# The last layer of the first expert network with its inner units stationary and its tokens' features moving

## The chip, the cores and the metric

The kernel runs on one core of a Trainium2 chip. The metric is the device time of one execution in microseconds (us). A core has five engines that run beside each other and meet at semaphores: TensorE (PE in the profile; its weight loads have a row of their own, PEld), VectorE (DVE), ScalarE (ACT), GpSimd (POOL) and SyncE (SP). TensorE reads two operands from the on-chip memory: one is loaded into the array ahead (the stationary one, a LDWEIGHTS in the trace), the other moves through it (MATMUL), one column after the other. It writes to PSUM, which has eight banks of 128 x 512 float32.

## The reference

There are 128 graphs of 128 tokens with 128 features each. Four layers follow one another, each added to its input:

```python
x = x + _L0_gnn_ref(_layernorm(x), adj, L0_gnn_W, L0_gnn_a)
x = x + _L0_ffn_ref(_layernorm(x), L0_ffn_router_w, ..., L0_ffn_W2, L0_ffn_b2)
x = x + _L1_gnn_ref(_layernorm(x), adj, L1_gnn_W, L1_gnn_a, L1_gnn_bias)
x = x + _L1_ffn_ref(_layernorm(x), L1_ffn_router_w1, ..., L1_ffn_expert_b3)
```

The change is in the second of them, the first expert network (`f0` in the kernel). A router picks one of 32 experts for each token; each expert has 32 inner units:

```python
idx = jnp.argmax(logits, axis=-1)
h = jax.nn.relu(jnp.einsum('nd,ndh->nh', xf, W1[idx]) + b1[idx])
out = jax.nn.relu(jnp.einsum('nh,nhd->nd', h, W2[idx]) + b2[idx])
```

## The kernel before

Graphs go in groups of four, so that a tile is 128 x 512: 128 features by 4 x 128 tokens, or the other way round. There are 32 groups. The work of a group is cut into pieces (`f0_down5`, `p0_flip`, ...), and each engine has a list of pieces written out by hand (`PE_ORDER`, `ACT_ORDER`, `DVE_ORDER`, `POOL_ORDER`, `SP_ORDER`) with a lag for each: in one pass of the loop the engine runs every piece once, each for the group that its lag says, so that a pass works on five groups at different depths. Engines run their lists strictly in order; a piece waits at semaphores for what it reads. Most passes run in a loop, those at both ends are written out.

The network `f0` computes all 32 experts' 1024 inner units, as eight chunks of 128. `f0_up0` to `f0_up7` multiply the normed features (features on partitions) by the first weights, with a bias matmul that also pushes the units of every expert not chosen far below zero. ScalarE's `f0_hi` pieces (L655) take the relu rounded to float32r, a float32 with fewer bits that TensorE takes in one pass; VectorE's `f0_lo` pieces (L1006) take what the rounding left. Both keep three buffers. `f0_down0` to `f0_down7` (in PE's list, three at the end of the previous layer's turn-back, then scattered between the last `up` pieces, and the last three at the head of the next pass) add `W2.T @ h` into one PSUM bank, `out_bank`: three float32r matmuls per chunk (`three`, L1091 to L1093: high weights by high units, high by low, low by high), each with 128 x 128 of weights stationary and 512 token columns moving. The result has features on partitions and tokens in columns. So three more steps turn it back: ScalarE's `t0_sum` (L662) takes its relu out of PSUM, TensorE's `t0_turn` (L1316) transposes its four graphs into `gate_bank`, and VectorE's `t0_add` (L1016) adds that to the held input and writes `x2`. Next in VectorE's list after `t0_add` is `f1_lo1_0` (L1022), without which TensorE can't start the middle layer of the second expert network (`f1_mid0`, L1341 and after).

`gate_bank` and `out_bank` are shared with that second network, `f1`: its gates stand in `gate_bank`, its own sum in `out_bank`, and it is turned back by `f1_turn` at the same L1316.

Of the kernel before, what the change touches and what calls it, by code (L numbers as in the profile page):

```python
# [7 lines left out]
F32R = mybir.dt.float32r  # L8
# [68 lines left out]
def four_layer_kernel(nc, x, adj, g0_w, g0_w_turned, g0_a, g1_w, g1_w_turned, g1_a, g1_bias,  # L77
# [19 lines left out]
    with ctx:  # L97
        def sb(name, shape, dt=F32):
            return ctx.enter_context(nc.sbuf_tensor(name, shape, dt))
# [70 lines left out]
        for k, src in (("g0", x0), ("p0", x1), ("g1", x2), ("p1", x3)):  # L170
            norm[k] = dict(
                src=src, stats=sb(f"{k}_stats", [P, GB, 6]), mean_var=sb(f"{k}_mean_var", [P, GB, 2]),
                var_eps=sb(f"{k}_var_eps", [P, GB]), rstd=sb(f"{k}_rstd", [P, GB]),
                normed=sb(f"{k}_normed", [P, GB, D]), centred=sb(f"{k}_centred", [P, GB, D]),
                **{s: sem(f"{k}_{s}") for s in ("stats_done", "var_ready", "eps_added", "rstd_ready", "centred_ready",
                                                "normed_ready", "flipped")})
# [3 lines left out]
        for k, w, w_turned, a in (("g0", g0_w, g0_w_turned, g0_a), ("g1", g1_w, g1_w_turned, g1_a)):  # L180
# [58 lines left out]
            hi=[sb(f"f0_hi{i}", [P, T], F32R) for i in range(3)],  # L239
            lo=[sb(f"f0_lo{i}", [P, T], F32R) for i in range(3)], sum_t=sb("f0_sum_t", [P, T]),  # L240
            **{s: sem(f"f0_{s}") for s in (
                "up_done", "hi_ready", "lo_ready", "down_done", "sum_ready", "sum_flipped", "x_ready")})
        f1 = dict(
# [47 lines left out]
        def flat(tile):  # L291
            return tile[:, :, :].rearrange("p b n -> p (b n)")
# [243 lines left out]
        def _(act):  # L536
# [121 lines left out]

            def f0_tail(g):
                act.wait_ge(f0["down_done"], nth(g, CH - 1, CH))  # L660
                earlier(act, f0["sum_flipped"], g)
                nc.scalar.activation(f0["sum_t"][:, :], out_bank[:, :], ACT.Relu).then_inc(f0["sum_ready"], 1)  # L662

            def f1_relu1(e):
# [33 lines left out]
            def f1_tail(g):  # L698
# [7 lines left out]
                      "p1_hidden": p1_hidden, "p1_exps": p1_exps, "p1_exp_next": p1_exp_next,  # L706
                      "p1_exp_gap": p1_exp_gap, "p1_spread": p1_spread, "t0_sum": f0_tail,
                      "f1_sum": f1_tail}
# [15 lines left out]
        def _(dve):  # L724
# [361 lines left out]
        def _(pe):  # L1086
# [222 lines left out]
            def tail(f):  # L1309
                def piece(g):  # L1310
                    pe.wait_ge(f["sum_ready"], g + 1)

                    if f is f0:
                        reached(pe, f1["x_ready"], g, -F1_BEHIND)
                    for b in range(GB):
                        last = nc.tensor.transpose(per_graph(gate_bank, b), per_graph(f["sum_t"], b),  # L1316
                                                   ident[:, :])
                    last.then_inc(f["sum_flipped"], 1)
                return piece

# [12 lines left out]
            def f1_mid(e):  # L1333
                def piece(g):
                    if e == 0:
                        reached(pe, f0["x_ready"], g, F1_BEHIND - 1)
                        if isinstance(g, int):
                            earlier(pe, f1["x_ready"], g)
                    else:
                        pe.wait_ge(f1["gated_ready"], nth(g, e - 1, E1))  # L1340
                    M(gate_bank[:, :], pick16[:, e, :], p1["spread"][:, :], start=True, stop=True)\  # L1341
                        .then_inc(f1["gate_done"], 1)
                    pe.wait_ge(f1["lo1_ready"], nth(g, e, E1))
                    three(f1_mid_bank[e], "w2_f1", columns(e), f1["hi1"][e % 2], f1["lo1"][e % 2],
                          True, True).then_inc(f1["mid_done"], 1)
                return piece

            def f1_down(e):
                def piece(g):
                    if e == 0:  # L1350
# [80 lines left out]
```

## Time and profile before

| | us |
|---|---|
| median of 3 runs | 1518.82 (1516.44 to 1519.09) |
| the profiled execution, its own time | 1516.46 |
| its span in the trace | 1514.4 |
| TensorE busy | 1346.3 (89%) |
| VectorE busy | 1246.0 (82%) |
| ScalarE busy | 936.5 (62%) |
| GpSimd busy | 648.5 (43%) |

The span is the time from the first to the last instruction in the trace; about 2 us of the execution lie outside it. Busy time is the union of an engine's instructions. A matmul's duration in the trace holds its way through the array as well, which overlaps with the next one; so the price of one in a dense row is the distance from its start to the next start, not its duration.

### The profile page before, as it was taken

What the parts mean: (1) busy time and instruction counts of PE and PEld (TensorE: products, weight loads), DVE (VectorE), ACT (ScalarE), POOL (GpSimd) and SP (SyncE); (2) the same over time, 40 slices, a digit from 0 to 9 for tenths busy, and PEclk for the clock granted to TensorE, in tenths of its full rate; (3) what the DMA queues carried; (4) which work ended last, traced back from release to release, by engine and by line L of the source; (5) the groups of instructions that cost most, each with busy time, mean ns of one, the idle gap of its engine ahead of it and who ended that gap; (6) DMA issues with size and microseconds to landing.
All of it is one profiled execution on the core that took longest, in us unless ns stands there. A gap on an engine that the chain in (4) does not pass through costs nothing.

```text
span 1514.4 us, 27655 instructions
## 1 busy us (share of the span) xinstructions
PE 1346.3 (89%) x6820; PEld 954.6 (63%) x6820; DVE 1246.0 (82%) x3782; ACT 936.5 (62%) x2113; POOL 648.5 (43%) x977
## 2 busy tenths in 40 slices
PE   2588999999999999999999999999999999999876
PEld 1456666667666666666666666666666766666543
DVE  5568888888888888888888889888888988887653
ACT  1245666666666766666666666667666666666544
POOL 3445444445444444544444454444444443443120
PEclk9989999999999999999999999999999999999999
DMA  3100000000000000000000000000000000000000
GB/s 114 35 22 22 28 22 22 18 23 28 28 28 21 28 14 21 28 28 28 21 28 14 21 28 28 28 21 28 14 21 28 28 28 21 28 14 8 15 8 14
DMA packets 72399, 37.71 MB, mean 25 GB/s; under 512 B 3889, under 2 KB 71601, under 8 KB 72369
## 3 DMA queue, kind: packets, MB, share of 16 engines
q1 hardware_dynamic: 71360, 37.04, 8.2%
q10 hardware_dynamic: 1008, 0.33, 0.1%
q8 instruction: 12, 0.20, 0.1%
q14 instruction: 19, 0.15, 0.0%
HBM read 28.97 MB, written 8.39 MB: 25 GB/s over the span
## 4 chain that ended last, share of the span: by engine, by line
PE 63%; DVE 21%; issue 9%; ACT 3%; POOL 1%; DVEq 1%; SPq 1%; DMA 0%; ACTq 0%; POOLq 0%
PE out_bank L1354 8%; PE hid_bank L1091 7%; PE hid_bank L1093 7%; PE hid_bank L1092 7%; DVE f_lo L1022 6%; PE out_bank L1091 4%; PE out_bank L1093 4%; PE out_bank L1092 4%; DVE f_gated L1035 4%; PE hid_bank L1292 3%; PE value_bank L1187 3%; PE gate_bank L1341 2%; DVE g_scores L846 2%; PE value_bank L1233 2%; DVE x L885 2%
## 5 line engine op out<-in xcount | busy, mean ns | idle before, releaser
L693 ACT ACTIVATE f_relu<-hid_bank,b_f 128x512 f32<-128x512 f32 x192 | 132.3, 689 | 219.0 <-PE hid_bank L1093 218.9
L1091 PE MATMUL hid_bank<-p_hi,w_f_hi 128*128 128x512 f32 x448 | 230.6, 515 | 1.4 <-ACT p_spread L646 1.4
L655 ACT ACTIVATE f_hi<-hid_bank 128x512 fp32r<-128x512 f32 x256 | 153.3, 599 | 121.5 <-PE hid_bank L1093 93.8
L1035 DVE TENSOR_TENSOR f_gated<-f_relu,gate_bank 128x512 f32<-128x512 f32 x192 | 130.8, 681 | 118.5 <-PE out_bank L1354 107.7
L1022 DVE TENSOR_TENSOR f_lo<-f_relu,f_hi 128x512 fp32r<-128x512 f32 x192 | 211.5, 1102 | 10.1 <-ACT f_hi L682 9.6
L1354 PE MATMUL out_bank<-f_gated,w_full 128*128 128x512 f32 x384 | 193.7, 600 | 0.6 <-DVE f_gated L1035 0.6
L519 POOL TENSOR_TENSOR p_lo<-p_full,p_hi 128x512 fp32r<-128x512 f32 x64 | 81.9, 1280 | 243.6 <-ACT p_full L613 243.6
L1006 DVE SCALAR_TENSOR_TENSOR f_lo<-hid_bank,f_hi 128x512 fp32r<-128x512 f32 x256 | 171.9, 681 | 8.9 <-ACT f_hi L655 5.6
L1093 PE MATMUL hid_bank<-p_hi,w_f_lo 128*128 128x512 f32 x448 | 178.9, 399 | 0.0
L1092 PE MATMUL hid_bank<-p_lo,w_f_hi 128*128 128x512 f32 x448 | 177.8, 397 | 0.0
L671 ACT ACTIVATE f_relu<-hid_bank,b_f 128x512 f32<-128x512 f32 x192 | 132.3, 689 | 2.3 <-PE hid_bank L1093 1.7
L1341 PE MATMUL gate_bank<-p_spread,pick 128*128 128x512 bf16 x192 | 74.6, 388 | 63.4 <-DVE f_gated L1035 63.3
L1091 PE MATMUL hid_bank<-f_hi,w_f_hi 128*128 128x512 f32 x192 | 102.4, 534 | 30.5 <-DVE f_lo L1022 30.3
L682 ACT ACTIVATE f_hi<-hid_bank,b_f 128x512 fp32r<-128x512 f32 x192 | 128.2, 687 | 0.1
L1091 PE MATMUL out_bank<-f_hi,w_f_hi 128*128 128x512 f32 x256 | 112.7, 440 | 1.3 <-DVE f_lo L1006 1.2
L458 POOL TENSOR_TENSOR g_dst_parts<-g_src_dst,one_sb 128x4 bf16<-128x4 f32 x64 | 13.7, 215 | 220.7 <-DVE g_src_dst L824 220.7
L572 ACT ACTIVATE g_probs<-g_leaky,g_neg_leaky_max 128x128 f32<-128x128 f32 x256 | 99.5, 397 | 12.7 <-DVE g_neg_leaky_max L863 12.1
L1093 PE MATMUL out_bank<-f_hi,w_f_lo 128*128 128x512 f32 x256 | 101.7, 397 | 0.0
L1092 PE MATMUL out_bank<-f_lo,w_f_hi 128*128 128x512 f32 x256 | 101.2, 395 | 0.0
L1292 PE MATMUL hid_bank<-p_spread,b_f 128*128 128x512 bf16 x256 | 99.8, 390 | 0.8 <-ACT p_spread L620 0.7
L1091 PEld LDWEIGHTS hid_bank<-p_hi,w_f_hi 128*128 128x128 f32 x448 | 87.3, 195 | 19.7 <-issue 9.6
L1093 PEld LDWEIGHTS hid_bank<-p_hi,w_f_lo 128*128 128x128 f32 x448 | 85.3, 190 | 19.9
(155 smaller groups left out, 3334.6 us busy)
## 6 DMA issues: line engine op xcount, KB each, us to landing
g_adj<-in_adj SPq DMA_DIRECT2D x64, 256.0 KB, 3.1
x<-in_x SPq DMA_DIRECT2D x32, 256.0 KB, 2.9
out_x<-x SPq DMA_DIRECT2D x32, 256.0 KB, 2.3
w_f_raw<-in_f_w SPq DMA_DIRECT2D x2, 512.0 KB, 6.0
w_f_raw<-in_f_w SPq DMA_DIRECT2D x2, 384.0 KB, 6.9
b_f_raw<-in_f_b SPq DMA_DIRECT2D x1, 512.0 KB, 3.4
pick_f<-in_gate_pick SPq DMA_DIRECT2D x1, 384.0 KB, 4.2
w_full<-in_f_w SPq DMA_DIRECT2D x1, 384.0 KB, 4.8
```

Of the source, the lines that this page charges most:

```text
L655: nc.scalar.activation(f0["hi"][c % 3][:, :], f0_bank[c][:, :], ACT.Relu)\
L671: nc.scalar.activation(f1["relu1"][e % 2][:, :], f1_up_bank[e][:, :], ACT.Relu, bias=b1_f1[:, e:e + 1]).then_inc(f1["relu1_ready"], 1)
L682: nc.scalar.activation(f1["hi1"][e % 2][:, :], f1_up_bank[e][:, :], ACT.Relu, bias=b1_f1[:, e:e + 1]).then_inc(f1["hi1_ready"], 1)
L693: nc.scalar.activation(f1["relu2"][e % 2][:, :], f1_mid_bank[e][:, :], ACT.Relu, bias=b2_f1[:, e:e + 1])\
L1006: V.scalar_tensor_tensor(f0["lo"][c % 3][:, :], f0_bank[c][:, :], 0.0, f0["hi"][c % 3][:, :].bitcast(F32), ALU.max, ALU.subtract).then_inc ...
L1022: V.tensor_tensor(f1["lo1"][e % 2][:, :], f1["relu1"][e % 2][:, :], f1["hi1"][e % 2][:, :].bitcast(F32), ALU.subtract)\
L1035: V.tensor_tensor(f1["gated"][e % 2][:, :], f1["relu2"][e % 2][:, :], gate_bank[:, :], ALU.mult).then_inc(f1["gated_ready"], 1)
L1091: M(bank[:, :], hi[w][:, cols], x_hi[:, :], start=start, stop=False)
L1092: M(bank[:, :], hi[w][:, cols], x_lo[:, :], start=False, stop=False)
L1093: return M(bank[:, :], lo[w][:, cols], x_hi[:, :], start=False, stop=stop)
L1292: M(f0_bank[c][:, :], bias16["b1_f0"][:, columns(c)], p0["spread"][:, :], start=True, stop=False)
L1354: M(out_bank[:, :], w3_full[:, columns(e)], f1["gated"][e % 2][:, :], start=False, stop=e == E1 - 1).then_inc(f1["down_done"], 1)
```

## The change

The eight `down` pieces of `f0` swap their operands. For each graph of the group the inner units of its 128 tokens become the stationary operand, and 128 columns of the second weights move. The output then has tokens on partitions, as the residual has. A chunk is 12 matmuls with 128 moving columns (3 for each of 4 graphs) in place of 3 with 512. The bank is opened by one bfloat16 matmul of zeros by the identity over its 512 columns, and the bias is added by four bfloat16 matmuls of 128 columns. `t0_sum` leaves ScalarE's list and `t0_turn` leaves TensorE's. `t0_add` waits for the last `down` piece and does relu and addition in one instruction that reads `out_bank`. The pieces of `f1` that waited for `t0_sum` or `t0_add` because of the shared banks get their waits changed: `f1_down0` waits for `t0_add` (it reads `out_bank` last now), `f1_mid0` for the previous `f1_add`, and `f1_turn` for the last gated product. All other pieces keep their places.

```diff
 PE_ORDER = [
     (2, "f0_down5"), (4, "f1_up0"), (2, "f0_down6"), (2, "f0_down7"), (3, "g1_flip_probs"),
-    (4, "f1_up1"), (2, "t0_turn"), (1, "p0_flip"), (3, "g1_mix"), (4, "f1_mid0"), (4, "f1_up2"),
+    (4, "f1_up1"), (1, "p0_flip"), (3, "g1_mix"), (4, "f1_mid0"), (4, "f1_up2"),
...
-    (2, "g1_softmax"), (3, "f1_relu1_0"), (1, "t0_sum"), (2, "g1_probs_t"), (3, "f1_hi1_0"),
+    (2, "g1_softmax"), (3, "f1_relu1_0"), (2, "g1_probs_t"), (3, "f1_hi1_0"),
...
-            def f0_tail(g):
-                act.wait_ge(f0["down_done"], nth(g, CH - 1, CH))
-                earlier(act, f0["sum_flipped"], g)
-                nc.scalar.activation(f0["sum_t"][:, :], out_bank[:, :], ACT.Relu).then_inc(f0["sum_ready"], 1)
...
             def f0_tail(g):
-                dve.wait_ge(f0["sum_flipped"], g + 1)
+                dve.wait_ge(f0["down_done"], nth(g, CH - 1, CH))
...
-                V.tensor_tensor(flat(x2), flat(x1_held), gate_bank[:, :], ALU.add).then_inc(f0["x_ready"], 1)
+                V.scalar_tensor_tensor(flat(x2), out_bank[:, :], 0.0, flat(x1_held), ALU.max,
+                                       ALU.add).then_inc(f0["x_ready"], 1)
...
                     if c == 0:
                         reached(pe, f1["sum_ready"], g, -F1_BEHIND)
-                        M(out_bank[:, :], bias16["b2_f0"][:, :], p0["spread"][:, :], start=True,
-                          stop=False)
+                        M(out_bank[:, :], ident16[:, :], zeros16[:, :], start=True, stop=False)
+                        for b in range(GB):
+                            M(per_graph(out_bank, b), per_graph(p0["spread"], b), bias16["b2_f0"][:, :],
+                              start=False, stop=False)
                     pe.wait_ge(f0["lo_ready"], nth(g, c, CH))
-                    three(out_bank, "w2_f0", columns(c), f0["hi"][c % 3], f0["lo"][c % 3], False,
-                          c == CH - 1).then_inc(f0["down_done"], 1)
-                return piece
...
+                    h_hi, h_lo = f0["hi"][c % 3], f0["lo"][c % 3]
+                    w_hi, w_lo = hi["w2_f0"][:, columns(c)], lo["w2_f0"][:, columns(c)]
                     for b in range(GB):
...
+                        o = per_graph(out_bank, b)
+                        M(o, per_graph(h_hi, b), w_hi, start=False, stop=False)
+                        M(o, per_graph(h_hi, b), w_lo, start=False, stop=False)
+                        last = M(o, per_graph(h_lo, b), w_hi, start=False, stop=c == CH - 1 and b == GB - 1)
+                    last.then_inc(f0["down_done"], 1)
...
                     if e == 0:
-                        reached(pe, f0["sum_ready"], g, F1_BEHIND - 1)
+                        reached(pe, f0["x_ready"], g, F1_BEHIND - 1)
```

The first place is TensorE's list where a group's `down` pieces begin, in a pass of the middle. Names stand for the output, then the operands; the number is that of the buffer. Before, the bank is opened by the bias and the first chunk is three rows:

```order
L1302 MATMUL out_bank<-p0_spread,b2_f0_16 128x512 [waits f1_sum_ready]
L1091 MATMUL out_bank<-f0_hi0,w2_f0_hi 128x512 [waits f0_lo_ready]
L1092 MATMUL out_bank<-f0_lo0,w2_f0_hi 128x512
L1093 MATMUL out_bank<-f0_hi0,w2_f0_lo 128x512
L1091 MATMUL out_bank<-f0_hi1,w2_f0_hi 128x512 [waits f0_lo_ready]
```

Now the same place on TensorE, up to the second graph of the first chunk, opens with zeros and four bias rows; lines are those of the changed kernel:

```order
L1301 MATMUL out_bank<-zeros16,ident16 128x512 [waits f1_sum_ready]
L1303 MATMUL out_bank<-b2_f0_16,p0_spread 128x128 x4
L1310 MATMUL out_bank<-w2_f0_hi,f0_hi0 128x128 [waits f0_lo_ready]
L1311 MATMUL out_bank<-w2_f0_lo,f0_hi0 128x128
L1312 MATMUL out_bank<-w2_f0_hi,f0_lo0 128x128
L1310 MATMUL out_bank<-w2_f0_hi,f0_hi0 128x128
L1311 MATMUL out_bank<-w2_f0_lo,f0_hi0 128x128
L1312 MATMUL out_bank<-w2_f0_hi,f0_lo0 128x128
```

The last three rows come four times for each chunk, once for each graph, and the wait stands at the first of the twelve alone.

The second place is TensorE's list right behind the last `down` piece. Before, `t0_turn` stands between `f1_up1` and `p0_flip`:

```order
L1221 MATMUL flip_bank<-ident,g1_probs 128x128 x3
L1091 MATMUL hid_bank1<-p1_hi,w1_f1_hi 128x512 [waits f0_lo_ready]
L1092 MATMUL hid_bank1<-p1_lo,w1_f1_hi 128x512
L1093 MATMUL hid_bank1<-p1_hi,w1_f1_lo 128x512
L1311 REGISTER_ALU
L318 REGISTER_ALU [waits f0_sum_ready]
L1316 MATMUL gate_bank<-ident,f0_sum_t 128x128 [waits f1_x_ready]
L1316 MATMUL gate_bank<-ident,f0_sum_t 128x128 x3
L1118 MATMUL flip_bank<-ident,p0_normed 128x128 [waits g1_probs_t_ready,p0_normed_ready]
```

Now TensorE goes from `f1_up1` to `p0_flip` at once:

```order
L1220 MATMUL flip_bank<-ident,g1_probs 128x128 x3
L1090 MATMUL hid_bank1<-p1_hi,w1_f1_hi 128x512 [waits f0_lo_ready]
L1091 MATMUL hid_bank1<-p1_lo,w1_f1_hi 128x512
L1092 MATMUL hid_bank1<-p1_hi,w1_f1_lo 128x512
L1117 MATMUL flip_bank<-ident,p0_normed 128x128 [waits g1_probs_t_ready,p0_normed_ready]
```

The four transposes and both of their waits are gone from here.

The third place is VectorE's list around `t0_add`, before:

```order
L873 RECIPROCAL g1_row_rcp<-g1_row_sum 128x4 [waits g1_x_ready,g1_probs_ready]
L1016 TENSOR_TENSOR x2<-x1_held,gate_bank 128x512 [waits g1_normed_ready,x2_bias_ready,x1_held_ready,f0_sum_flipped]
L1022 TENSOR_TENSOR f1_lo1_0<-f1_relu1_0,f1_hi1_0 128x512 [waits f1_hi1_ready,f1_relu1_ready]
L885 SCALAR_TENSOR_TENSOR x3<-value_bank,g1_row_rcp,x2_bias 128x128 [waits p1_normed_ready,g1_row_rcp_ready,x3_held_ready,x2_bias_ready,g1_mixed]
L1022 TENSOR_TENSOR f1_lo1_1<-f1_relu1_1,f1_hi1_1 128x512 [waits f1_hi1_ready,f1_relu1_ready]
```

And after, on the same engine:

```order
L871 RECIPROCAL g1_row_rcp<-g1_row_sum 128x4 [waits g1_x_ready,g1_probs_ready]
L1014 SCALAR_TENSOR_TENSOR x2<-out_bank,x1_held 128x512 [waits g1_normed_ready,x2_bias_ready,x1_held_ready,f0_down_done]
L1021 TENSOR_TENSOR f1_lo1_0<-f1_relu1_0,f1_hi1_0 128x512 [waits f1_hi1_ready,f1_relu1_ready]
L883 SCALAR_TENSOR_TENSOR x3<-value_bank,g1_row_rcp,x2_bias 128x128 [waits p1_normed_ready,g1_row_rcp_ready,x3_held_ready,x2_bias_ready,g1_mixed]
L1021 TENSOR_TENSOR f1_lo1_1<-f1_relu1_1,f1_hi1_1 128x512 [waits f1_hi1_ready,f1_relu1_ready]
```

The row stays in its place; what it waits for has changed from the transposes to the last `down` piece.

## Rows read from the trace of the kernel before

**Rows 1.** The page, sections 1 and 2: busy time, and TensorE's granted clock.
```profile
PE 1346.3 (89%) x6820; PEld 954.6 (63%) x6820; DVE 1246.0 (82%) x3782; ACT 936.5 (62%) x2113; POOL 648.5 (43%) x977
...
PEclk9989999999999999999999999999999999999999
```

**Rows 2.** Busy time by window: PE, PEld, DVE, ACT, POOL, then clock, DMA.
```profile
500.00:544.00 44.00, 41.22 (x214) 29.43 (x214) 38.40 (x118) 29.15 (x66) 19.96 (x31) 1.00 0.08 24
```

**Rows 3.** The chain that ended last, 745 to 812 us: start, length, what.
```profile
749.18 0.46 PE gate_bank L1316 x4
...
793.23 0.46 PE gate_bank L1316 x4
793.90 0.23 PE out_bank L1091
...
794.60 0.23 PE out_bank L1091
...
800.30 0.24 PE flip_bank L1275 x4
...
804.00 0.25 PE out_bank L1093
...
806.46 0.79 DVE f_lo L1022
```

**Rows 4.** Who waited for whom, PE, 400 to 1200 us: total, times, longest.
```profile
PE gate_bank L1341 <- DVE f_gated L1035: 32.2, 54, 0.9
PE hid_bank L1091 <- DVE f_lo L1022: 17.9, 36, 0.7
```

**Rows 5.** PE's matmuls in order of time: start, length (us), line, operands, count.
```profile
806.09 1.06 PE L1233 MATMUL value_bank<-g_values,g_probs_t 128*128 128x128 f32 x8
806.98 0.38 PE L1341 MATMUL gate_bank<-p_spread,pick 128*128 128x512 bf16 x1
...
830.43 0.95 PE L1267 MATMUL score_bank<-rt,p_hidden 128*128 128x6 f32 x8
831.24 1.14 PE L1233 MATMUL value_bank<-g_values,g_probs_t 128*128 128x128 f32 x8
832.21 0.38 PE L1292 MATMUL hid_bank<-p_spread,b_f 128*128 128x512 bf16 x1
...
849.24 0.60 PE L1316 MATMUL gate_bank<-ident,f_sum_t 128*128 128x128 f32 x4
849.68 0.60 PE L1118 MATMUL flip_bank<-ident,p_normed 128*128 128x128 f32 x4
```

**Rows 6.** Weight loads in order of time, 848 us, same columns.
```profile
848.43 0.19 PEld L1091 LDWEIGHTS hid_bank<-p_hi,w_f_hi 128*128 128x128 f32 x1
848.54 0.19 PEld L1092 LDWEIGHTS hid_bank<-p_lo,w_f_hi 128*128 128x128 f32 x1
```

**Rows 7.** Groups by shape, PEld, 400 to 1200 us: busy, mean ns, idle before.
```profile
L1092 PEld LDWEIGHTS out_bank<-f_lo,w_f_hi 128*128 128x128 f32 x149 | 28.3, 190 | 4.4
```

**Rows 8.** All engines in order of time behind the last `down` piece.
```profile
848.30 0.60 ACT L662 ACTIVATE f_sum_t<-out_bank 128x512 f32<-128x512 f32 x1
...
849.88 0.69 DVE L1016 TENSOR_TENSOR x<-x_held,gate_bank 128x512 f32<-128x512 f32 x1 [0.48 <-PE gate_bank L1316]
...
850.48 1.53 DVE L1022 TENSOR_TENSOR f_lo<-f_relu,f_hi 128x512 fp32r<-128x512 f32 x1
...
852.07 0.50 PE L1091 MATMUL hid_bank<-f_hi,w_f_hi 128*128 128x512 f32 x1 [0.68 <-DVE f_lo L1022]
```

**Rows 9.** Windows of 1 us while the pipeline fills, columns of rows 2.
```profile
83.00:84.00 1.00, 1.00 (x7) 1.00 (x7) 0.00 (x0) 0.00 (x0) 0.00 (x0) 0.59 0.00 0
...
113.00:114.00 1.00, 1.00 (x9) 0.76 (x8) 0.97 (x6) 0.00 (x0) 1.00 (x2) 1.00 0.00 0
...
117.00:118.00 1.00, 0.36 (x4) 0.34 (x4) 0.51 (x1) 0.00 (x0) 0.86 (x3) 0.65 0.00 0
...
124.00:125.00 1.00, 0.46 (x2) 0.00 (x0) 1.00 (x5) 1.00 (x5) 0.81 (x1) 0.93 0.00 0
```

More of the change, by code:

```diff
@@ L123, in four_layer_kernel @@
         ones16 = sb("ones16", [KR, P], BF16)
+        zeros16 = sb("zeros16", [P, T], BF16)
         minus_half = sb("minus_half", [P, GB])
@@ L173, in four_layer_kernel @@
                 var_eps=sb(f"{k}_var_eps", [P, GB]), rstd=sb(f"{k}_rstd", [P, GB]),
-                normed=sb(f"{k}_normed", [P, GB, D]), centred=sb(f"{k}_centred", [P, GB, D]),
+                normed=sb(f"{k}_normed", [P, GB, D]),
+                centred=sb(f"{k}_centred", [P, GB, D]) if k in ("g0", "p0") else None,
                 **{s: sem(f"{k}_{s}") for s in ("stats_done", "var_ready", "eps_added", "rstd_ready", "centred_ready",
@@ L239, in four_layer_kernel @@
             hi=[sb(f"f0_hi{i}", [P, T], F32R) for i in range(3)],
-            lo=[sb(f"f0_lo{i}", [P, T], F32R) for i in range(3)], sum_t=sb("f0_sum_t", [P, T]),
+            lo=[sb(f"f0_lo{i}", [P, T], F32R) for i in range(3)],
             **{s: sem(f"f0_{s}") for s in (
-                "up_done", "hi_ready", "lo_ready", "down_done", "sum_ready", "sum_flipped", "x_ready")})
+                "up_done", "hi_ready", "lo_ready", "down_done", "x_ready")})
         f1 = dict(
@@ L388, in _ @@
             nc.gpsimd.memset(ones16[:, :], 1.0)
+            nc.gpsimd.memset(zeros16[:, :], 0.0)
             nc.gpsimd.memset(minus_half[:, :], -0.5)
@@ L706, in _ @@
                       "p1_hidden": p1_hidden, "p1_exps": p1_exps, "p1_exp_next": p1_exp_next,
-                      "p1_exp_gap": p1_exp_gap, "p1_spread": p1_spread, "t0_sum": f0_tail,
+                      "p1_exp_gap": p1_exp_gap, "p1_spread": p1_spread,
                       "f1_sum": f1_tail}
@@ L1301, in piece, with f1_tail @@
                         reached(pe, f1["sum_ready"], g, -F1_BEHIND)
-                        M(out_bank[:, :], bias16["b2_f0"][:, :], p0["spread"][:, :], start=True,
-                          stop=False)
+                        M(out_bank[:, :], ident16[:, :], zeros16[:, :], start=True, stop=False)
+                        for b in range(GB):
+                            M(per_graph(out_bank, b), per_graph(p0["spread"], b), bias16["b2_f0"][:, :],
+                              start=False, stop=False)
                     pe.wait_ge(f0["lo_ready"], nth(g, c, CH))
-                    three(out_bank, "w2_f0", columns(c), f0["hi"][c % 3], f0["lo"][c % 3], False,
-                          c == CH - 1).then_inc(f0["down_done"], 1)
-                return piece
[L1309 to L1318, printed above, removed]
-                return piece
+                    h_hi, h_lo = f0["hi"][c % 3], f0["lo"][c % 3]
+                    w_hi, w_lo = hi["w2_f0"][:, columns(c)], lo["w2_f0"][:, columns(c)]
+                    for b in range(GB):
+                        o = per_graph(out_bank, b)
[3 more added lines that the diff above has]
+                    last.then_inc(f0["down_done"], 1)
+                return piece
+            def f1_tail(g):
+                pe.wait_ge(f1["sum_ready"], g + 1)
+                pe.wait_ge(f1["gated_ready"], nth(g, E1 - 1, E1))
+                for b in range(GB):
+                    last = nc.tensor.transpose(per_graph(gate_bank, b), per_graph(f1["sum_t"], b),
+                                               ident[:, :])
+                last.then_inc(f1["sum_flipped"], 1)
             def f1_up(e):
@@ L1335, in piece @@
                     if e == 0:
-                        reached(pe, f0["x_ready"], g, F1_BEHIND - 1)
-                        if isinstance(g, int):
-                            earlier(pe, f1["x_ready"], g)
+                        earlier(pe, f1["x_ready"], g)
                     else:
@@ L1360, in _ @@
                       "p0_route": p0_route, "p0_turn": p0_spread, "p1_hide": p1_hidden,
-                      "p1_route": p1_route, "p1_turn": p1_spread, "t0_turn": tail(f0),
-                      "f1_turn": tail(f1)}
+                      "p1_route": p1_route, "p1_turn": p1_spread, "f1_turn": f1_tail}
             for k in gnn:
```

## The prediction

> **What bounds the kernel now.** I read the busy times first. TensorE is busy 89% of the span [rows 1] and, in a pass of the middle, 41.2 of 44.0 us, with VectorE at 38.4 [rows 2]. The passes repeat: the chain of work that ended last goes through the same transposes at 749.18 and at 793.23 us, 44.05 us apart [rows 3]. From there to the end of `f0_down7` at about 804.25 us every piece of that chain is TensorE's, and all eight `down` pieces lie in it or right beside it in the same dense list. Behind it the chain leaves TensorE: it goes through VectorE's `f_lo` at 806.46 [rows 3]. This is where TensorE waits at all: in the 18 passes from 400 to 1200 us it waited 32.2 us at `gate_bank` for VectorE's gated products and 17.9 us for its `f_lo`, together 2.8 us a pass [rows 4]. So a pass has two parts. In the one with the `down` pieces a us more on TensorE is a us more of time. In the other, behind `f0_down7`, what counts is when VectorE gets through `t0_add` and `f1_lo1_0`.
>
> **The chunks.** A chunk is now 0.70 us: two successive chunks start at 793.90 and 794.60 [rows 3], three matmuls at 0.233. The change puts 12 matmuls of 128 columns in its place, each with a load of its own: in the trace TensorE loads the high weights for L1091 and again for L1092, which follows with the same weights, so nothing is spared when an operand stays [rows 7]. What such a narrow float32r matmul takes, no row shows. It moves a quarter of the columns, so a quarter of 0.233, 0.058, would be the floor if the loads were free. They are not. Loads of 128 x 128 in four-byte numbers come at a fixed pace when nothing else holds them: two float32r loads start at 848.43 and 848.54, 0.11 apart [rows 6]. Narrow float32 work shows the same pace in the matmuls: the eight records with only 6 moving columns take 830.43 to 831.24, 0.101 each; four transposes with 128 columns take 849.24 to 849.68, 0.110 each; the eight records of a 128-column product take 806.09 to 806.98, 0.111 each, and once 0.121 (831.24 to 832.21) [rows 5]. With 512 columns the load hides under the moving columns; with 128 it doesn't. I take 0.110, that of the one-record transposes, which is also the float32r load pace. A chunk is then 12 x 0.110 = 1.32 us, 0.62 more, and eight of them cost 4.96 us a group. The bounds: 0.101 gives 4.1 us, 0.125 (a little over the slowest row) gives 6.4 us.
>
> The Trainium skill, "TensorE: Matmul & The Clock Gate", section "Back-to-back issue gap", states about 81 ns for each pair of load and matmul at 128 columns. With it a chunk would be an estimated 0.97 us, and the eight 2.2 us dearer, not 5.0. No row here with four-byte operands is that fast; the first rival has a pace near it, worked out from rows.
>
> **Opening the bank.** The zero matmul has the shape and type of the old bias matmul and replaces it. Four bfloat16 matmuls of 128 columns come on top; four bfloat16 transposes of that size take 0.24 us (the piece at 800.30) [rows 3]. +0.24 us a group, in the dense part.
>
> **What is removed, and what is late next.** ScalarE loses 0.60 us a group at L662 [rows 8], from an engine that is busy two thirds of a pass; alone this is worth nothing. TensorE loses the four transposes, 0.44 us [rows 5]. But they lie behind `f0_down7`, where TensorE then waits 0.68 us for `f_lo` anyway [rows 8]; taken alone their 0.44 us would mostly lengthen that wait. The real gain is VectorE's. It stood idle for 0.48 us in front of L1016 for the transposes, then began `f1_lo1_0` at 850.48, some 2.2 us behind the end of `f0_down7` (848.26) [rows 8]. In the changed kernel `t0_add` can start as soon as `f0_down7` ends. What is late next is ScalarE's `f1_hi1_0`, which waits in its list for the transposed probabilities and ends about 1.7 us behind `f0_down7`. So `f1_lo1_0`, and with it the whole part behind, comes about 0.5 us earlier: -0.5 us a group, between 0 and -0.8. `t0_add` itself costs what it cost: relu and addition are one instruction on the same 512 columns. It reads `out_bank` where ScalarE did, so `f1_down0` waits for it now; that piece stands several us later in the list and the wait is covered. VectorE's pieces ahead of `t0_add` (the `f0_lo` of the last chunk, `f1_add`, the statistics) must not become late: `f0_hi7` waits for `f0_down4`, and behind that there are 3 x 1.32 + 0.70 us of TensorE, against some 4 us of ScalarE and VectorE. They end close to `f0_down7`, covered by a little; what slips eats into the 0.5.
>
> **Small waits in the dense part.** From the transposes at 793.23 to 804.25 there are 11.0 us. The pieces in it at their dense prices add to about 10.4: one turn 0.44, four bias matmuls and one score matmul at 0.22, eight chunks and four `up` or `f1_up` trebles at 0.70, two small transposes at 0.24. Some 0.6 us are short waits for VectorE's rows and `f_lo`. With TensorE slower here, VectorE has more time, and I let 0.3 us of them go (0 to 0.6).
>
> **The sum.** 4.96 + 0.24 - 0.5 - 0.3 = 4.40 us a group, and each of the 32 groups goes through its `down` pieces once with TensorE as what is waited for, in the filling passes too. 32 x 4.40 = 141 us on the profiled execution's own 1516.46 (span 1514.4 and 2 around it): 1657 us. That execution lies at the lower end of the three runs, 2.4 us under their median of 1518.82, which is less than the step from one row's price to the next. With 0.101 and 1.1 us regained it is 3.2 x 32, 1620; with 0.125 and 0.3 regained 6.3 x 32, 1719.
>
> **Rivals.**
> - *The loads are somewhat cheaper than in the float32 rows, or one is spared* (1568 to 1606). If the second matmul of each graph finds its inner units still loaded, a pair costs 0.11 + 0.06 and the chunk 12 - 4 = 8 loads, about 1.12 us: +0.42 x 8, less the rest, 2.8 x 32, 1606. Against it stands the second load of the same weights [rows 7]. If the pace lies halfway between the bfloat16 transposes' 0.06 and the 0.101 of the narrowest float32 records [rows 3, 5], 0.081, the chunk is 0.97: +0.27 x 8, 1.6 net, 1568.
> - *Not slower* (1498). The mechanism: float32r loads for narrow matmuls go as fast as those of the bfloat16 transposes (0.06 each) [rows 3]. Then a chunk stays at about 0.70 and what remains is the shorter way through `t0_add` less the opening of the bank: (0.24 - 0.8) x 32, 1498. It decides at 0.064 us a matmul: 8 x (12 x 0.064 - 0.70) = 0.54, about what 0.8 less 0.24 pays. Against it, the two loads 0.11 apart [rows 6].
> - *The narrow float32r matmul falls to float32's price* (2000). A float32 matmul of 128 columns is two records, 0.222 us (from 806.09) [rows 5]. If float32r keeps its single pass only at wide shapes, a chunk is 2.66 us: +1.96 x 8 = 15.7, 15.1 a group net, 483 us. Nothing in the trace shows a narrow float32r matmul, so nothing excludes it; for one pass speaks that every float32r matmul is one record of 0.233 at 512 columns.
> - *The clock falls.* In the steady passes TensorE is granted 1.00, its 2.4 GHz [rows 2]. While the pipeline fills it falls towards 1.2 GHz, at 83 and at 117 us, after stretches with little on TensorE (VectorE's and GpSimd's turn), and comes back at 124, some 7 us later [rows 9]. Now a run of three chunks moves columns only half of the time (0.053 of 0.110). If that counts as too little, each pass loses half of about 7 us: 3.4 x 32 = 109 on top, 1766. Against it: the narrow matmuls packed up to 114 us still ran at 1.00 [rows 9], and the fall followed a gap.
>
> **Chances and range.** The forecast case, 1620 to 1719, has 68%. Cheaper loads have 5%, the clock 8%, float32's price 13%, not slower 6%. The first three together hold 81%, so the range goes from 1568, rounded down to 1565, to 1770. A change of 0.2% (3 us) is about what a measurement here can tell from none: faster 6%, the same 1%, slower 93%.
>
> **What would show each step.** The rows of L1310 to L1312: 96 records a group, one each, starts 0.11 apart, and as many loads; if starts are 0.06 or 0.22 apart, the second or the third rival holds. The first row of a chunk to the first of the next 1.32 us. A pass of 48.4 us. VectorE's row at L1014 starting within 0.2 us of the last `down` matmul, and `f1_lo1_0` some 1.7 us behind it. The clock row at 9 throughout. TensorE's waits at `gate_bank` staying about 1.8 us a pass. The prediction is wrong if the load doesn't set the pace of narrow matmuls, or if the dense part isn't what ends last.

## The result, and the profile after

The changed kernel takes 1643.72 us (median of 4 runs, 1642.89 to 1644.39) against 1518.62 us for the kernel before (median of 4 runs; the three of them in the table above give 1518.82): a ratio of 1.0827, with a 95% interval of 1.0808 to 1.0845. The prediction was 1657 us, 1565 to 1770, slower with 93%.

The page of the changed kernel, sections 1 and 2, answers to [rows 1]; the window of one pass to [rows 2]:

```profile
PE 1493.9 (91%) x8998; PEld 1157.4 (71%) x9124; DVE 1210.7 (74%) x3782; ACT 916.8 (56%) x2081; POOL 642.1 (39%) x978
...
PEclk9989999999999999999999999999999999999989
```

```profile
500.00:547.90 47.90, 45.82 (x283) 35.84 (x287) 37.24 (x120) 28.60 (x66) 19.78 (x30) 1.00 0.07 22
```

TensorE is busier, all others less. Its clock stays at 1.00, 2.4 GHz, in the pass. ScalarE's 20 us less are the 32 copies that went; VectorE's 35 us less were not in the change at all, and that is the clue followed below.

The chain that ended last, in order of time (start, length, what), answers to [rows 3]:

```profile
810.12 0.45 PE gate_bank L1320 x4
810.57 0.21 PE out_bank L1301
810.79 0.22 PE out_bank L1303 x4
...
826.23 0.46 PE flip_bank L1220 x4
...
832.10 0.39 PE gate_bank L1342
...
857.95 0.45 PE gate_bank L1320 x4
```

A pass lasts 857.95 - 810.12 = 47.83 us, before 44.01 to 44.05. The dense part, from the second network's turn-back to the end of the last `down` piece, went from 11.02 us (793.23 to 804.25 [rows 3]) to 16.11 us (810.12 to 826.23): +5.09. The part behind it went from about 33.0 to 31.72 us: -1.27. Together 3.82 us a group, 122 us over 32 groups; the profiled executions differ by 1642.89 - 1516.46 = 126 us, so some 4 us came from the passes that fill and drain. Of TensorE's waits in a pass, those for the gated products are what they were (1.7 us a pass, 1.8 before), and those for `f1_lo1` fell from 1.0 to 0.3 us.

TensorE's matmuls and its weight loads in a chunk (start, length):

```profile
864.34 0.27 PE L1310 MATMUL out_bank<-w_f_hi,f_hi 128*128 128x128 f32 x1
864.45 0.28 PE L1311 MATMUL out_bank<-w_f_lo,f_hi 128*128 128x128 f32 x1
864.56 0.28 PE L1312 MATMUL out_bank<-w_f_hi,f_lo 128*128 128x128 f32 x1
864.67 0.28 PE L1310 MATMUL out_bank<-w_f_hi,f_hi 128*128 128x128 f32 x1
```

```profile
864.27 0.19 PEld L1310 LDWEIGHTS out_bank<-w_f_hi,f_hi 128*128 128x128 f32 x1
864.39 0.19 PEld L1311 LDWEIGHTS out_bank<-w_f_lo,f_hi 128*128 128x128 f32 x1
864.50 0.19 PEld L1312 LDWEIGHTS out_bank<-w_f_hi,f_lo 128*128 128x128 f32 x1
```

One record each, starts 0.111 us apart, and every matmul has its load, L1311 too, whose stationary operand is that of L1310. Twelve make 1.33 us a chunk.

Behind the last `down` piece (it ends at 874.07 in this pass), VectorE, TensorE's next gate matmul and GpSimd stand like this; it answers to [rows 8]:

```profile
874.11 0.69 DVE L1014 SCALAR_TENSOR_TENSOR x<-out_bank,x_held 128x512 f32<-128x512 f32 x1 [1.07 <-PE out_bank L1312]
875.84 0.92 DVE L1021 TENSOR_TENSOR f_lo<-f_relu,f_hi 128x512 fp32r<-128x512 f32 x1 [1.05 <-ACT f_hi L680]
...
877.91 1.36 DVE L1021 TENSOR_TENSOR f_lo<-f_relu,f_hi 128x512 fp32r<-128x512 f32 x1
...
879.93 0.39 PE L1342 MATMUL gate_bank<-p_spread,pick 128*128 128x512 bf16 x1 [0.17 <-DVE f_gated L1034]
```

```profile
874.06 1.04 POOL L435 TENSOR_TENSOR g_centred<-x,g_mean_var 128x512 f32<-128x512 f32 x1
875.18 1.04 POOL L441 TENSOR_TENSOR g_normed<-g_centred,g_rstd 128x512 f32<-128x512 f32 x1
```

And the kernel before, in the pass of [rows 8], where the last `down` piece ended at 848.26:

```profile
850.42 1.04 POOL L432 TENSOR_TENSOR g_centred<-x,g_mean_var 128x512 f32<-128x512 f32 x1
...
851.54 1.37 POOL L438 TENSOR_TENSOR g_normed<-g_centred,g_rstd 128x512 f32<-128x512 f32 x1
...
852.97 1.74 DVE L1022 TENSOR_TENSOR f_lo<-f_relu,f_hi 128x512 fp32r<-128x512 f32 x1
...
855.36 0.39 PE L1341 MATMUL gate_bank<-p_spread,pick 128*128 128x512 bf16 x1 [0.35 <-DVE f_gated L1035]
```

`t0_add` starts 0.04 us behind the last `down` piece and `f1_lo1_0` 1.77 us behind it, as predicted. But `f1_lo1_0` also got shorter, 0.92 us in place of 1.53 [rows 8], and GpSimd's normalisation of the first layer, which lay right beside it before (2.2 us behind the last `down` piece), now starts as that piece ends. TensorE starts `f1_mid0` (L1091 before, at 852.07 [rows 8]; L1090 now, at 876.82) 2.75 us behind the last `down` piece in place of 3.81: 0.45 us from the earlier start and 0.61 from the shorter `f1_lo1_0`. The second difference, `f1_lo1_1`, got shorter too, 1.36 us in place of 1.74, and by TensorE's next gate matmul (L1342, before L1341) the gain is 1.24 us (5.86 in place of 7.10 behind the piece), which is the whole of it.

### The profile page after: what moved, and what is told of

It reads as the page before. It is cut to its first block, busy times and chain, and to the rows that moved or that the text cites. A ratio compares the mean times of both kernels' runs of the same rounds, so it can differ in the third digit from the quotient of the medians.

```text
span 1640.8 us, 32073 instructions
## 1 busy us (share of the span) xinstructions
PE 1493.9 (91%) x8998; PEld 1157.4 (71%) x9124; DVE 1210.7 (74%) x3782; ACT 916.8 (56%) x2081; POOL 642.1 (39%) x978
## 4 chain that ended last, share of the span: by engine, by line
PE 73%; DVE 15%; issue 7%; POOL 1%; ACT 1%; DVEq 1%; SPq 1%; DMA 0%; POOLq 0%; ACTq 0%
PE hid_bank L1090 8%; PE out_bank L1355 7%; PE out_bank L1311 7%; PE out_bank L1312 7%; PE hid_bank L1092 7%; PE hid_bank L1091 7%; PE out_bank L1310 7%; PE value_bank L1232 4%; DVE f_gated L1034 3%; DVE f_lo L1021 3%; PE value_bank L1186 3%; PE flip_bank L1117 2%; PE gate_bank L1342 2%; DVE g_scores L844 2%; PE hid_bank L1291 2%
## 5 line engine op out<-in xcount | busy, mean ns | idle before, releaser
L1311 PE MATMUL out_bank<-w_f_lo,f_hi 128*128 128x128 f32 x1024 | 281.8, 275 | 0.0
L1312 PE MATMUL out_bank<-w_f_hi,f_lo 128*128 128x128 f32 x1024 | 281.8, 275 | 0.0
L1310 PE MATMUL out_bank<-w_f_hi,f_hi 128*128 128x128 f32 x1024 | 280.2, 274 | 0.0
L1090 PE MATMUL hid_bank<-p_hi,w_f_hi 128*128 128x512 f32 x448 | 232.5, 519 | 2.2 <-ACT p_spread L649 1.4
L1021 DVE TENSOR_TENSOR f_lo<-f_relu,f_hi 128x512 fp32r<-128x512 f32 x192 | 184.5, 961 | 41.8 <-ACT f_hi L680 41.2
L1311 PEld LDWEIGHTS out_bank<-w_f_lo,f_hi 128*128 128x128 f32 x1024 | 196.3, 192 | 2.9
L1310 PEld LDWEIGHTS out_bank<-w_f_hi,f_hi 128*128 128x128 f32 x1024 | 196.2, 192 | 2.9
L1312 PEld LDWEIGHTS out_bank<-w_f_hi,f_lo 128*128 128x128 f32 x1024 | 196.6, 192 | 0.0
L1091 PE MATMUL hid_bank<-p_lo,w_f_hi 128*128 128x512 f32 x448 | 178.3, 398 | 0.0
L1090 PE MATMUL hid_bank<-f_hi,w_f_hi 128*128 128x512 f32 x192 | 102.3, 533 | 39.0 <-DVE f_gated L1034 26.9
L844 DVE SCALAR_TENSOR_TENSOR g_scores<-score_bank,g_src_dst,g_masked 128x128 f32<-128x128 f32 x256 | 72.0, 344 | 44.6 <-PE score_bank L1209 44.6
```

Source lines behind the costliest of these rows:

```text
L1021: V.tensor_tensor(f1["lo1"][e % 2][:, :], f1["relu1"][e % 2][:, :], f1["hi1"][e % 2][:, :].bitcast(F32), ALU.subtract)\
L1090: M(bank[:, :], hi[w][:, cols], x_hi[:, :], start=start, stop=False)
L1091: M(bank[:, :], hi[w][:, cols], x_lo[:, :], start=False, stop=False)
L1310: M(o, per_graph(h_hi, b), w_hi, start=False, stop=False)
L1311: M(o, per_graph(h_hi, b), w_lo, start=False, stop=False)
L1312: last = M(o, per_graph(h_lo, b), w_hi, start=False, stop=c == CH - 1 and b == GB - 1)
```

## Experiments

The kernel before ran beside each set of experiments, at medians of 1517.95 to 1519.65 us, and each ratio is to its own set. So differences of 2 or 3 us between sets say little.

**The removal alone.** The changed kernel with wide chunks and the old bias:

```diff
-                        M(out_bank[:, :], ident16[:, :], zeros16[:, :], start=True, stop=False)
-                        for b in range(GB):
-                            M(per_graph(out_bank, b), per_graph(p0["spread"], b), bias16["b2_f0"][:, :],
-                              start=False, stop=False)
+                        M(out_bank[:, :], bias16["b2_f0"][:, :], p0["spread"][:, :], start=True,
+                          stop=False)
...
+                    three(out_bank, "w2_f0", columns(c), f0["hi"][c % 3], f0["lo"][c % 3], False,
+                          c == CH - 1).then_inc(f0["down_done"], 1)
```

> The changed kernel with the chunks and the bias as they were before (three matmuls of 512 columns), but with t0_add reading out_bank directly: the removal alone. It leaves out the turn-back, so features and tokens stand the wrong way round in what is added. Theory 1 (the removal is worth by itself what the two traces show behind the last down piece, about 1.3 us a group): near 1518 - 1.3 x 32 = 1477 us. Theory 2 (it is worth the 0.5 us of the prediction, the other 0.8 us came from VectorE and GpSimd having more time beside a slower TensorE): near 1502 us.

Measured: 1479.55 us, ratio 0.9741 (0.9725 to 0.9757), 38 us less than before, 1.2 us a group. Theory 1 for this kernel: the removal by itself is worth more than twice what I gave it. VectorE's rows show how:

```profile
829.58 0.69 DVE L1021 TENSOR_TENSOR f_lo<-f_relu,f_hi 128x512 fp32r<-128x512 f32 x1
```

```profile
829.01 1.01 POOL L424 TENSOR_TENSOR g_rstd<-g_var_eps,minus_half 128x4 f32<-128x4 f32 x1
829.99 1.18 POOL L435 TENSOR_TENSOR g_centred<-x,g_mean_var 128x512 f32<-128x512 f32 x1
```

`f1_lo1_0` came half a us earlier, as worked out, and so slipped in front of GpSimd's instruction of 128 x 512: 0.69 us long in place of 1.53. The two overlap still, from 829.99 to 830.27, but now it is GpSimd's instruction that is longer, 1.18 us in place of 1.04.

**The narrow matmuls alone.** The kernel before with the narrow chunks and the new opening, and with `t0_sum`, `t0_turn` and the old `t0_add` kept:

```diff
-                    three(out_bank, "w2_f0", columns(c), f0["hi"][c % 3], f0["lo"][c % 3], False,
-                          c == CH - 1).then_inc(f0["down_done"], 1)
...
+                    for b in range(GB):
+                        o = per_graph(out_bank, b)
+                        M(o, per_graph(h_hi, b), w_hi, start=False, stop=False)
+                        M(o, per_graph(h_hi, b), w_lo, start=False, stop=False)
+                        last = M(o, per_graph(h_lo, b), w_hi, start=False, stop=c == CH - 1 and b == GB - 1)
+                    last.then_inc(f0["down_done"], 1)
```

> The kernel before with the narrow chunks and the new opening of the bank, but still with ScalarE's copy, TensorE's transposes and VectorE's addition from gate_bank: the matmuls alone. What is turned back is already the right way round, so this leaves the layer's sum wrongly laid out. Theory 1 (both halves add up): 1518 + 5.06 x 32 = 1680 us. Theory 2 (part of the gain behind comes from the slower chunks and stays): about 1518 + 125 + 16 = 1659 us.

Measured: 1646.04 us, 1.0845 (1.0827 to 1.0863). That is below both figures, and only 2.3 us above the changed kernel. So the two halves don't add: the removal saves 38 us beside wide chunks and 2 us beside narrow ones. Theory 1 falls for this side. The chain of this kernel has the same two parts as that of the changed one:

```profile
814.11 0.45 PE gate_bank L1326 x4
...
831.22 0.70 ACT f_hi L684
...
832.44 0.69 DVE f_lo L1024
...
861.97 0.45 PE gate_bank L1326 x4
```

The pass is 47.86 us. The last `down` piece ends at 830.23, so the dense part is 16.12 us and the part behind it 31.74, with the turn-back in place. `f1_lo1_0` starts as late behind that piece as before, 2.21 us, but is 0.69 us long. GpSimd's row:

```profile
830.20 1.04 POOL L434 TENSOR_TENSOR g_centred<-x,g_mean_var 128x512 f32<-128x512 f32 x1
```

It starts as that piece ends, not 2.2 us later. VectorE's wait in front of `t0_add` for the transposes, between 400 and 1200 us, in the kernel before and in this one (total, times, longest):

```profile
DVE x L1016 <- PE gate_bank L1316: 8.5, 18, 0.5
```

```profile
DVE x L1018 <- PE gate_bank L1326: 45.4, 17, 2.7
```

With 5 us more of TensorE's work in the dense part, VectorE is ready for `t0_add` 2.7 us ahead of its operand, in place of 0.5. It does the first layer's statistics sooner too, and GpSimd's two instructions, which need them, are over (832.36) when `f1_lo1_0` starts (832.44).

**Eight matmuls a chunk in place of twelve.** It leaves out the high units by the low weights:

```diff
                         M(o, per_graph(h_hi, b), w_hi, start=False, stop=False)
-                        M(o, per_graph(h_hi, b), w_lo, start=False, stop=False)
```

> The changed kernel without the second of the three passes (high units by low weights), 8 matmuls a chunk in place of 12; it leaves out that part of the product. If each narrow matmul costs 0.111 us and all lie on the path: 4 x 8 x 0.111 = 3.55 us a group less, 1644 - 114 = 1530 us; if a part of the passes is no longer bound by TensorE, somewhat more than that.

Measured: 1544.90 us, 1.0173 (1.0153 to 1.0194): 99 us under the changed kernel, not 114. The chain says where the 15 us are:

```profile
808.03 0.46 PE gate_bank L1319 x4
...
820.56 0.47 PE flip_bank L1220 x4
...
852.78 0.45 PE gate_bank L1319 x4
```

The dense part is 12.53 us, 3.58 less, which is the 32 matmuls at 0.111. The part behind is 32.22 us, 0.5 longer than in the changed kernel. With less on TensorE, VectorE is a little late again: TensorE's waits for `f1_lo1` and for the gated products are 0.6 and 1.9 us a pass here, 0.3 and 1.7 in the changed kernel, and these add to about the 0.5.

**The same with 256 columns moving.** The remaining matmul of the high units moves two chunks' weights into two graphs' places, which adds something else than the layer's sum:

```diff
-                        M(o, per_graph(h_hi, b), w_hi, start=False, stop=False)
-                        M(o, per_graph(h_hi, b), w_lo, start=False, stop=False)
+                        M(per_graph(out_bank, b // 2, 2 * N), per_graph(h_hi, b),
+                          hi["w2_f0"][:, min(c, CH - 2) * P:min(c, CH - 2) * P + 2 * P], start=False, stop=False)
```

> As two_passes, but the remaining matmul of the high units moves 256 columns of weights (two chunks' worth) into two graphs' places; what it adds is not the layer's sum. Theory of the load (the 0.11 us is the stationary operand's load, columns hide beside it): same time as two_passes within a few us, starts still 0.11 apart. Theory of the columns (narrow float32r columns move at half pace, and that is the 0.11): each such matmul 0.21, chunk 1.3 us, time near that of the changed kernel, 1640 us.

Measured: 1549.08 us, 1.0201 (1.018 to 1.0221), 4 us above the last kernel, far from 1640.

```profile
811.11 0.33 PE L1310 MATMUL out_bank<-w_f_hi,f_hi 128*128 128x256 f32 x1
811.28 0.22 PE L1312 MATMUL out_bank<-w_f_hi,f_lo 128*128 128x128 f32 x1
811.34 0.33 PE L1310 MATMUL out_bank<-w_f_hi,f_hi 128*128 128x256 f32 x1
```

A pair takes 0.23 us (811.11 to 811.34) with 384 columns, against 0.222 for two matmuls with 256 columns in all. Within the pair the starts are 0.17 and 0.06 apart, not 0.11 each as expected, but the sum is that of two loads. Another 128 columns cost 0.008 us a matmul by these rows and 0.004 by the time (4.2 us over 1024 of them): the columns hide.

**Two bfloat16 parts in place of two float32r parts.** The same 12 matmuls, less precise (two parts of 8 bits):

```diff
+            part = BF16 if name == "w2_f0" else F32R
...
-            hi=[sb(f"f0_hi{i}", [P, T], F32R) for i in range(3)],
-            lo=[sb(f"f0_lo{i}", [P, T], F32R) for i in range(3)],
+            hi=[sb(f"f0_hi{i}", [P, T], BF16) for i in range(3)],
+            lo=[sb(f"f0_lo{i}", [P, T], BF16) for i in range(3)],
```

> The changed kernel with the inner units and the second weights split into two bfloat16 parts in place of two float32r parts, nothing left out but precision: the same 12 matmuls of 128 columns a chunk. Theory of the load: bfloat16 weights load in 0.06 us as in the transposes, chunk 0.67 to 0.72 us, a pass 5 us shorter, 1470 to 1485 us. Theory of a fixed price of a narrow matmul: 0.11 us a start as before, 1640 us.

Measured: 1481.02 us, 0.9751 (0.9735 to 0.9768). The matmuls start 0.056 us apart:

```profile
818.07 0.22 PE L1312 MATMUL out_bank<-w_f_lo,f_hi 128*128 128x128 bf16 x1
818.12 0.22 PE L1313 MATMUL out_bank<-w_f_hi,f_lo 128*128 128x128 bf16 x1
818.18 0.22 PE L1311 MATMUL out_bank<-w_f_hi,f_hi 128*128 128x128 bf16 x1
```

A chunk of twelve is 0.67 us, no dearer than the three wide ones, and what is left is the removal: 38 us less than before, as in the wide kernel. The price of the change is that of four-byte operands, and nothing about narrow matmuls as such. This run changes the type of both operands, so by itself it can't say which of them is paid for; pair256 says that it isn't the moving one. What remains is the load. It has that pace by itself too: in the kernel before, the two loads of [rows 6], at 848.43 and 848.54, stand 0.11 apart where their wide matmuls stand 0.31 apart:

```profile
848.46 0.48 PE L1091 MATMUL hid_bank<-p_hi,w_f_hi 128*128 128x512 f32 x1
...
848.77 0.40 PE L1092 MATMUL hid_bank<-p_lo,w_f_hi 128*128 128x512 f32 x1
```

The Trainium skill, "TensorE: Matmul & The Clock Gate", states in "LDWEIGHTS (loading the stationary operand)" that a load takes its columns over 1.2 GHz, an estimated 107 ns for 128. The same page of the Trainium skill states in "Weight-path perf modes — Fast Weight Load (FWL) and DoubleRow" that a faster way to load is used for 128 weights of types other than FP32. The runs agree, with float32r loading like FP32: 0.111 us for float32r, and no more than 0.056 for bfloat16. They differ from the 81 ns for a load and a matmul of 128 columns that the Trainium skill states in "Back-to-back issue gap": neither type has it, and the measured paces are what counts here.

**Opening the bank without zeros.** The changed kernel, with the first graph's bias as the opener:

```diff
-                        M(out_bank[:, :], ident16[:, :], zeros16[:, :], start=True, stop=False)
...
-                              start=False, stop=False)
+                              start=b == 0, stop=False)
```

> The changed kernel without the matmul of zeros; the first graph's bias matmul opens the bank, the other three find its flags cleared and write. Nothing is left out. It saves one bfloat16 matmul of 512 columns on the path, 0.21 x 32 = 7 us: 1637 us. If the opening hides beside anything, less.

Measured: 1637.09 us, 1.0774 (1.0756 to 1.0792), 6.6 us less than the changed kernel, 0.21 a group; its pass is 47.61 us, 0.22 shorter. The matmul of zeros lay on the path, whole.

**Both together.** The last two edits in one kernel.

> Both of the last two edits together. If TensorE still bounds the dense part: 7 us under bf16_narrow, 1463 to 1478 us. If VectorE or ScalarE has taken over there: no further gain.

Measured: 1474.89 us, 0.9709 (0.9693 to 0.9725), 6 us under bf16_narrow. This one beats both kernels, by 3% the one before; it keeps the change's layout and gives up precision in one layer.

**GpSimd's overlap taken away.** The kernel before, with the first layer's normalisation on GpSimd reduced to one column of each graph (the others are set to 1 once, ahead), so that the layer works on constants:

```diff
+                    if k == "g0":
+                        pool.wait_ge(q["rstd_ready"], g + 1)
+                        earlier(pool, q["flipped"], g)
+                        nc.gpsimd.tensor_tensor(q["normed"][:, :, 0:1], q["src"][:, :, 0:1],
+                                                wide(q["rstd"], 1), ALU.mult).then_inc(q["normed_ready"], 1)
+                        return
```

> The kernel before, with GpSimd's two instructions that normalise the first layer's input (1.04 and 1.37 us, beside VectorE's f1_lo1_0 and f1_lo1_1) left out but for one column of each graph; the first layer so works on constants. GpSimd isn't waited for on the chain there. Theory 1 (VectorE's difference of two SBUF tiles is stretched while GpSimd works, 1.5 us in place of 0.7, and this is the 0.8 us more that the changed kernel gained): L1022's mean falls from 1.10 us towards 0.85, a pass is 1.0 to 1.3 us shorter, 1475 to 1486 us. Theory 2 (the stretching has another cause): the duration stays and the time is 1518.

Measured: 1482.33 us, 0.976 (0.9743 to 0.9776), 37 us less, though GpSimd is busy 43% and TensorE doesn't wait for it there.

```profile
828.18 0.68 DVE L1029 TENSOR_TENSOR f_lo<-f_relu,f_hi 128x512 fp32r<-128x512 f32 x1
...
829.95 1.25 DVE L1029 TENSOR_TENSOR f_lo<-f_relu,f_hi 128x512 fp32r<-128x512 f32 x1
```

```profile
828.31 0.62 POOL L435 TENSOR_TENSOR g_normed<-x,g_rstd 128x4 f32<-128x4 f32 x1
```

`f1_lo1_0` (L1029 in this kernel) starts as late behind the last `down` piece as before, 2.22 us, and is 0.68 us long; `f1_lo1_1` is 1.25 us long in place of 1.74. Together they are 1.34 us shorter, against 1.2 us a group of time. GpSimd's output can't have been what was waited for: in the kernel before no wait of TensorE, VectorE or ScalarE between 400 and 1200 us names GpSimd. Theory 1 stands: starting behind a running 128 x 512 instruction of GpSimd's is what made `f1_lo1_0` 1.5 us long. What is left of GpSimd's work here starts 0.13 us behind it and doesn't lengthen it.

**The same beside narrow matmuls.** The same edit, in the kernel with the narrow matmuls alone and in the changed one.

> narrow_turned with GpSimd's two normalising instructions of the first layer left out as in no_apply. In the kernel before that gave 1.2 us a group. Theory 1 (the narrow chunks let VectorE and GpSimd get ahead, so that those instructions no longer lie beside f1_lo1_0): little is left to gain, under 0.4 us a group, 1633 to 1646 us. Theory 2 (narrow chunks and GpSimd's overlap have nothing to do with each other): again 1.2 us a group, 1608 us.

Measured: 1646.75 us, 1.0846 (1.0828 to 1.0864): no gain at all over narrow_turned's 1646.04.

> The changed kernel with the same two instructions left out. Theory 1: as above, under 0.4 us a group, 1631 to 1644 us. Theory 2: 1606 us.

Measured: 1640.90 us, 1.0809 (1.0791 to 1.0827), 3 us under the changed kernel, 0.1 a group and hardly clear of the noise. So the removal, GpSimd's overlap and the narrow chunks each free the same 1.2 us a group. Beside narrow chunks neither of the other two finds much left. That the removal and GpSimd's two instructions share it beside wide chunks is likely from the lengths of `f1_lo1` (0.91 us on average in either kernel, 1.10 before), but not shown, as that kernel was not run:

| | wide chunks | narrow chunks |
|---|---|---|
| turned back, as before | 1518.6 | 1646.0 |
| not turned back | 1479.6 | 1643.7 |
| turned back, GpSimd's two instructions out | 1482.3 | 1646.8 |
| not turned back, GpSimd's two out | not run | 1640.9 |

**Moving GpSimd's work instead.** The kernel before with two places in the lists changed:

```diff
-    (3, "g1_scores"), (2, "f0_lo5"), (3, "g1_leaky"), (2, "f0_lo6"), (2, "f0_lo7"), (5, "f1_add"),
-    (0, "g0_stats"), (0, "g0_aggregate"), (0, "g0_mask"), (3, "g1_row_rcp"), (2, "t0_add"),
+    (3, "g1_scores"), (2, "f0_lo5"), (3, "g1_leaky"), (2, "f0_lo6"), (2, "f0_lo7"), (0, "g0_stats"),
+    (0, "g0_aggregate"), (5, "f1_add"), (0, "g0_mask"), (3, "g1_row_rcp"), (2, "t0_add"),
...
-    (3, "g1_parts"), (4, "p1_parts"), (1, "p0_rstd"), (1, "p0_apply"), (4, "f1_hold"), (0, "g0_rstd"),
-    (0, "g0_apply"), (1, "p0_lo"), (0, "g0_parts"), (3, "p1_rstd"),
+    (3, "g1_parts"), (4, "p1_parts"), (1, "p0_rstd"), (1, "p0_apply"), (0, "g0_rstd"),
+    (0, "g0_apply"), (4, "f1_hold"), (1, "p0_lo"), (0, "g0_parts"), (3, "p1_rstd"),
```

> The kernel before with two places in the lists changed and nothing left out: VectorE takes the first layer's statistics ahead of f1_add, and GpSimd takes the first layer's normalisation ahead of its copy of x3, so that GpSimd's two long instructions start earlier beside VectorE's f1_lo1_0. Theory 1 (the overlap with GpSimd stretches f1_lo1_0): they start some 0.7 to 1.0 us earlier and clear a part of it, 0.2 to 0.8 us a group, 1493 to 1512 us. Theory 2 (no such overlap matters, or the copy of x3 now comes too late for g1_add): 1518 us or more.

Measured: 1532.87 us, 1.0101 (1.0085 to 1.0118), 15 us slower than the 1517.95 beside it. A miss. The groups of `f1_lo1` in the kernel before and in this one, between 400 and 1200 us (busy, mean ns), and a wait of VectorE's in this one (total, times, longest):

```profile
L1022 DVE TENSOR_TENSOR f_lo<-f_relu,f_hi 128x512 fp32r<-128x512 f32 x108 | 124.0, 1148 | 0.0
```

```profile
L1022 DVE TENSOR_TENSOR f_lo<-f_relu,f_hi 128x512 fp32r<-128x512 f32 x108 | 92.9, 861 | 0.0
```

```profile
DVE x L885 <- POOL x_held L511: 36.8, 18, 2.0
```

The overlap did clear: the six `f1_lo1` of a pass are 1.7 us shorter together. But `g1_add` overwrites `x3` and must wait until GpSimd has copied it, and the copy came 2.0 us too late in each of the 18 passes. That outweighs the 1.7. The second half of theory 2, the late copy, held.

> The same two places changed in the bfloat16 version without the matmul of zeros, nothing left out. There f1_lo1_0 already starts about 0.5 us earlier. If the remaining overlap costs something, up to 0.3 us a group: 1465 to 1475 us; if it doesn't, 1475 us.

Measured: 1529.02 us, 1.0077 (1.0059 to 1.0096), 54 us over bf16_no_zero, 1.7 a group. A miss again, and by the same late copy:

```profile
DVE x L884 <- POOL x_held L515: 36.8, 18, 2.0
```

Here `f1_lo1` gives nothing back (0.94 us on average, 0.92 in bf16_no_zero), so nearly all of the wait is time lost.

## Why the prediction was right, and where a term was wrong

The forecast held in sign and size: +138 us on the median forecast, +125 measured. By its steps:

- *The price of a narrow matmul.* 0.110 us taken from the transposes and the two float32r loads 0.11 apart [rows 5, 6]; 0.111 measured, and pair256 and bf16_narrow together leave the load as what is paid. The chunks: +0.62 predicted, 1.334 - 0.70 = +0.63 measured.
- *Nothing spared where an operand stays.* Held: L1311 loads again what L1310 has loaded.
- *Opening the bank.* 0.24 predicted, 0.22 in the chain for the four bias matmuls; the zeros another 0.21, as the old bias.
- *Small waits in the dense part.* 0.3 predicted. Chunks and opening add to 8 x 0.634 + 0.22 = 5.29, and the dense part grew by 5.09, so 0.2 went.
- *The part behind.* This term was wrong, in its size and in its cause. The prediction had "-0.5 us a group, between 0 and -0.8" and gave it to the removed wait in front of `t0_add`. Measured: -1.27, outside those bounds. The 0.5 us earlier start was there (1.77 against 2.22 us behind the last `down` piece), but the lengths of `f1_lo1_0` and `f1_lo1_1` were taken as fixed, and they aren't: 1.53 and 1.74 us right behind the start of a 128 x 512 instruction of GpSimd's, 0.92 and 1.36 in the changed kernel, where they start later into one, and 0.69 for the first in wide_direct and narrow_turned, where none is running when it starts. And in the changed kernel the gain can't be put down to the removal: narrow_turned gets all but 2.3 us of it with the turn-back in place, because slower chunks let VectorE and GpSimd catch up. The prediction weighed that VectorE gets time only for the dense part (0.3 us) and not for what comes behind.
- *The rivals.* The fall of the clock did not come: the page has the same row of tenths but for one slice near the end. float32's price and a free load are both excluded by the starts 0.111 apart. The point of no loss, 0.064 us a matmul, was not tested itself; that there is one is borne out, as at 0.056 the kernel is faster than before.

The 14 us between 1657 and the profiled execution's 1643 are, by these terms, 0.8 us a group too little credited behind (25 us), offset by 0.2 us a group more in the dense part (6 us) and by some 4 us more in the passes that fill and drain. So the total lies nearer to the forecast than its terms do; that is partly luck.

## What to carry to other kernels

Count loads, not columns, when a product's operands are swapped: with four-byte operands a matmul with 128 moving columns costs one load, 0.11 us here, and one with 256 beside it hardly more, so three wide matmuls at 0.70 us became twelve at 1.33; with bfloat16 the same twelve cost 0.67. A layout that spares a turn-back is worth having when the type lets the loads hide. And before a gain is put down to an edit, undo each half alone: here the removal saved 38 us by itself and 2 us beside the narrow chunks, since both halves freed the same stretch.

## What was not expected of the hardware

VectorE's difference of two SBUF tiles of 128 x 512 float32 (`f1_lo1`, L1022) takes 0.68 to 0.69 us when it starts first, and 1.5 to 1.7 us when it starts just behind an elementwise instruction of GpSimd's on SBUF. In the rows shown, whichever of two such instructions starts first keeps its length, and the other grows by the overlap less some 0.15 us: in wide_direct VectorE is first (0.69) and GpSimd's 1.04 us becomes 1.18; in the changed kernel GpSimd is first (1.04), ends 0.38 us into `f1_lo1_0`, and that one takes 0.92. GpSimd's small `g_rstd` (128 x 4), which runs ahead of and into `f1_lo1_0` in wide_direct, lengthens nothing. An engine that no wait of TensorE, VectorE or ScalarE names, busy 43%, cost 37 us of 1518 in this way (no_apply).
